# The router's low-rank product contracted over 128 rows with zeros instead of over 64

## The edit

B is laid out once, on partitions 0 to 63, for all 32 feature blocks; the lower 64 partitions of B's tile and of `mids` are zeroed by GpSimd, and the delta matmul takes all 128 partitions of both. The second copy of `mids` goes, and the waits count it no more. B's tile has twice the columns, and the program is built with a DMA scratch size of 8192.

```diff
-    nc = bass.Bass("TRN2", target_bir_lowering=False)
+    nc = bass.Bass("TRN2", target_bir_lowering=False, dynamic_dma_scratch_size=8192)
...
-    bc_in = nc.dram_tensor("bcat", [128, 2048], F32, kind="ExternalInput")
+    bc_in = nc.dram_tensor("bcat", [64, 4096], F32, kind="ExternalInput")
...
-    bcat = sb(st, "bcat_sb", [128, 2048], BF16)
+    bcat = sb(st, "bcat_sb", [128, 4096], BF16)
...
 def pe_delta(t, k):
         if k == 0:
             t.wait_ge(d_bcat, 16)
-            t.wait_ge(s_mid2, 2 * NC)
+            t.wait_ge(s_zero, 2)
+            t.wait_ge(s_mid2, NC)
...
-        half = slice(64 * (nb // 16), 64 * (nb // 16) + 64)
-        t.matmul(p_pr[k % 2][:], bcat[half, (nb % 16) * 128:(nb % 16 + 1) * 128], mids[half, c * TC:(c + 1) * TC],
+        t.matmul(p_pr[k % 2][:], bcat[:, nb * 128:(nb + 1) * 128], mids[:, c * TC:(c + 1) * TC],
                  start=True, stop=True).then_inc(s_dl, 1)
...
 def dve_mid(v, c):
         v.tensor_copy(mids[0:64, ch], p_gm[0:64, 0:TC]).then_inc(s_mid2, 1)
-        v.tensor_copy(mids[64:128, ch], p_gm[0:64, 0:TC]).then_inc(s_mid2, 1)
...
 def pool_program(g):
         pool_load_w(g, 2)
-        g.dma_start(bcat[:], bc_in.ap()).then_inc(d_bcat, 16)
+        g.memset(bcat[64:128, :], 0.0).then_inc(s_zero, 1)
+        g.memset(mids[64:128, :], 0.0).then_inc(s_zero, 1)
+        g.dma_start(bcat[0:64, :], bc_in.ap()).then_inc(d_bcat, 16)
```

More of the change, by code:

```diff
@@ L265, in build_nc @@
     d_out = [sem(f"d_out{i}") for i in range(2)]
-    s_ws, s_wsum, s_kv = (sem(n) for n in ("s_ws", "s_wsum", "s_kv"))
+    s_ws, s_wsum, s_kv, s_zero = (sem(n) for n in ("s_ws", "s_wsum", "s_kv", "s_zero"))
     s_one, s_cs, s_csum, s_sum, s_ncol, s_wide, s_rep, s_mbf, s_xn, s_var, s_ln, s_rstd, s_trig = (
@@ L383, in pe_transpose_v @@
         if START > p >= 2:
-            t.wait_ge(s_mid2, 2 * VT_CNT[p] - 2)
+            t.wait_ge(s_mid2, VT_CNT[p] - 1)
         elif p < START:
@@ L1052, in _host_shared @@
     aw_blk = np.ascontiguousarray(aw.reshape(32, 128, NR).transpose(1, 0, 2).reshape(128, 32 * NR))
-    bcat = np.ascontiguousarray(
-        Bm.transpose(0, 2, 1).reshape(64, 2, 2048).transpose(1, 0, 2).reshape(128, 2048).astype(f32))
+    bcat = np.ascontiguousarray(Bm.transpose(0, 2, 1).reshape(64, 4096).astype(f32))
     consts = np.zeros((128, 256), f32)
```

## What the kernel has to compute

```python
xn = layernorm(x)
s  = attention(xn, Wq, Wk, Wv, Wo)       # 32 heads, 8 KV heads of 128, rope, causal
# router: 4 experts of rank 16, the two best by logits, softmax of their logits as gates
mid   = einsum('tf,erf->ter', xn, A)      # 4 x 16 = 64 values per token
delta = sum_e gates[:, e] * (mid[:, e] @ B[e].T) * 4.0
x = x + s * silu(delta)
```

## Baseline

| what | value |
|---|---|
| median of 3 runs | 3121.83 us (3121.71 to 3122.97) |
| span of the profiled execution, slowest core | 3121.0 us |
| spans of the 8 cores | 3117.5 to 3121.0 us |
| PE busy | 3064.6 us (98%) |
| PEld busy | 1673.5 us (54%) |
| DVE busy | 1808.8 us (58%) |
| ACT busy | 1544.1 us (49%) |
| POOL busy | 61.8 us (2%) |
| chain that ended last, share of PE | 94% |
| of it output matmuls, L508 | 28% |
| of it delta matmuls, L495 | 1% |

### Profiler output for the unedited kernel

One profiled execution on the slowest core, in us unless ns is written; L12 is line 12 of the kernel. 1 busy time (PEld: TensorE's weight loads), 2 busy tenths in 40 slices (PEclk: granted clock), 3 DMA queues, 4 the chain that ended last, 5 costly groups with the idle time before them and its releaser, 6 DMA issues.

```text
span 3121.0 us, 64132 instructions; the slowest of 8 cores (3117.5 to 3121.0 us)
## 1 busy us (share of the span) xinstructions
PE 3064.6 (98%) x21648; PEld 1673.5 (54%) x21648; DVE 1808.8 (58%) x4169; ACT 1544.1 (49%) x3034; POOL 61.8 (2%) x120
## 2 busy tenths in 40 slices
PE   7899999999999999999999999999999999999999
PEld 4655555555555555555555555555444444444444
DVE  2777777777777777777777777787411111111111
ACT  0056777767777777767777776777400000000000
POOL 2000000000000000000000000000000000000000
PEclk8999999999999999999999999999999999999999
DMA  9811111111111111111111111127343443443441
GB/s 156 143 27 30 37 37 37 35 25 37 36 37 35 37 25 35 37 37 37 31 29 35 37 38 35 23 45 255 85 112 100 112 113 100 110 115 98 112 115 68
DMA packets 72604, 206.63 MB, mean 66 GB/s; under 512 B 8288, under 2 KB 24288, under 8 KB 61408
## 3 DMA queue, kind: packets, MB, share of 16 engines
q0 software_dynamic: 16704, 102.87, 18.9%
q1 hardware_dynamic: 55584, 99.65, 9.2%
HBM read 255.55 MB, written 49.81 MB: 98 GB/s over the span
## 4 chain that ended last, share of the span: by engine, by line
PE 94%; ACT 2%; DMA 1%; issue 1%; DVE 1%; POOL 0%; ACTq 0%; DVEq 0%; POOLq 0%
PE pp L373 42%; PE pp L508 28%; PE p_pt L462 8%; PE p_o L481 7%; PE ps L448 7%; DMA wg<-Wblk 1%; PE pp L495 1%; ACT ptt L590 1%; PE pg L335 1%; ACT pr L603 1%; PE prt L336 0%; PE pv L388 0%; DVE negm L901 0%; PE p_rep L350 0%; DVE outst L923 0%
## 5 line engine op out<-in xcount | busy, mean ns | idle before, releaser
L373 PE MATMUL pp<-xn,wg 128*128 128x512 bf16 x6016 | 1536.4, 380 | 2.1 <-DVE qraw L691 2.1
L901 DVE TENSOR_REDUCE negm<-ps 128x1 f32<-128x1024 f32 (+7 forms) x768 | 701.7, 914 | 243.8 <-PE ps L448 189.1
L590 ACT COPY ptt<-p_pt 128x1024 bf16<-128x1024 bf16 (+7 forms) x768 | 585.9, 763 | 449.0 <-PE p_pt L462 445.6
L373 PEld LDWEIGHTS pp<-xn,wg 128*128 128x128 bf16 x6016 | 528.9, 98 | 382.8 <-issue 8.8
L508 PE MATMUL pp<-xn,wg 128*128 128x512 bf16 x2816 | 631.1, 379 | 0.6 <-ACT xn L618 0.4
L923 DVE TENSOR_TENSOR outst<-pp,ost 128x512 f32<-128x512 f32 x128 | 88.5, 692 | 703.2 <-PE pp L508 703.2
L603 ACT ACTIVATE pr<-ps,negm 128x1024 bf16<-128x1024 f32 (+7 forms) x512 | 479.6, 937 | 7.4 <-DVE negm L901 7.0
L637 ACT ACTIVATE ost<-pp 128x512 bf16<-128x512 f32 x120 | 71.6, 597 | 800.1 <-PE pp L495 800.1
L508 PEld LDWEIGHTS pp<-xn,wg 128*128 128x128 bf16 x2816 | 266.9, 98 | 321.8 <-issue 19.6
L462 PEld LDWEIGHTS p_pt<-const_sb,pr 128*128 128x128 bf16 x4352 | 302.0, 98 | 180.6 <-issue 20.1
L462 PE MATMUL p_pt<-const_sb,pr 128*128 128x128 bf16 x4352 | 368.3, 219 | 13.9 <-ACT ptt L590 8.5
(11 more groups left out here) (94 smaller groups left out, 1412.1 us busy)
## 6 DMA issues: line engine op xcount, KB each, us to landing
wg<-Wblk POOLq DMA_DIRECT2D x47, 1024.0 KB, 8.6
xs<-xT SPq DMA_DIRECT2D x128, 256.0 KB, 4.0
outT<-outst SPq DMA_DIRECT2D x128, 256.0 KB, 2.9
wg<-Wo_blk POOLq DMA_DIRECT2D x22, 1024.0 KB, 10.1
xn<-xC POOLq DMA_DIRECT2D x32, 512.0 KB, 66.9
OTs<-ost SPq DMA_DIRECT2D x124, 128.0 KB, 1.7
xn<-OTs SPq DMA_DIRECT2D x4, 3968.0 KB, 14.5
wgx<-Wo_blk POOLq DMA_DIRECT2D x10, 1024.0 KB, 10.2
```

The lines of the kernel that those rows point to most:

```text
L373: mm = t.matmul(p_pr[p % 2][:], weights(o)[:, hb * 128:(hb + 1) * 128], xn[c][:, hb * TC:(hb + 1) * TC], start=(hb == 0), stop=(hb == NHB ...
L590: a.copy(ptt[s % NPT][:, 0:n], p_pt[:, 0:n]).then_inc(s_teva, 1)
L901: v.tensor_reduce(negm[:, k:k + 1], p_s[s % 2][:, 0:nb * 128], AX.X, ALU.max, negate=True).then_inc(s_max, 1)
```

## On the chip

The edit saved 0.84% of the run time.

The changed kernel takes 3096.2 us and the kernel before, run beside it, 3122.5 us (medians of six executions each). The ratio of the two kernels is 0.9916, with a 95% interval of 0.9901 to 0.9932: about 26 us less.

What follows compares the result with a forecast made beforehand. The prediction took TensorE to bound the kernel where the change acts; hiding both loads at 128 deltas saves 128 x 0.20 = 25 us, so 3121.8 - 25 = 3097 us, range 3093 to 3109 (3109 if only one is hidden).

Steps and rivals of the forecast that it cites:

- slack everywhere else: Output stage: matmuls follow one another without a pause, while the transfers and the other engines have slack.
- The sum: Around each delta in the output stage: both weight loads become hidden, 0.20 us per delta, 128 deltas, 25 us.
- the tile boundary: Between output tiles: the next matmul waits for semaphores and takes other weights, yet starts 0.22 us later, no loss.
- The rival: Gaps belong to the delta's place or operands, not its rows, and stay; part of the slower case, chance 0.04.
- one weight load, about 0.1 us, that is not hidden: At each of the two changes between 64 and 128 rows around a delta, about 0.1 us shows.
- The zeros: Delta matmul on 128 rows: its time goes with its columns, so the zeros cost nothing there.
- What was counted as zero: Four VectorE copies go and two GpSimd memsets come in the start-up, long before the first delta; both count zero.
- The feared slowdown of the loads of x: Smaller DMA scratch lets GpSimd issue 32 loads less far ahead: 0.5 us each, 3138 us; slower case, chance 0.04.

## Afterwards

### Why the prediction was right, and where its picture was too simple

The main cause of the measured outcome is the change of TensorE between 64 rows and 128 rows. The delta, the router's one matmul per output tile, ran on 64 rows among output matmuls on 128, so that the change came twice per delta. With the delta alone put back on 64 rows the kernel took 3121.5 us, as before the change; with 128 rows it takes 3096 us. That is about 25.5 us for 128 deltas, 0.20 us each, all on the engine that bounds the kernel.

**What bounds.** The prediction took the output stage as bound by TensorE alone, with slack everywhere else. That held: TensorE's busy time fell by 27.2 us and the span of the slowest core by 26.7 us (3121.0 to 3094.3). In 400 us of this stage the kernel before and then the changed one show (busy us and instructions of PE, PEld, DVE, ACT and POOL, then TensorE's granted clock, the DMA engines' busy share and GB/s):

```profile
2280.00:2680.00 400.00, 400.00 (x1801) 171.22 (x1800) 76.13 (x110) 32.84 (x55) 7.39 (x14) 1.00 0.41 106
2280.00:2680.00 400.00, 400.00 (x1855) 181.38 (x1854) 77.52 (x112) 34.04 (x57) 7.42 (x14) 1.00 0.49 111
```

TensorE is busy without a break in both, at the same granted clock of 1.00, and carries 54 matmuls more after the change; no other engine nears its limit.

**The size.** The sum was 128 x 0.20 = 25 us, from starts of matmuls that were 0.31 and 0.32 us apart around the delta and 0.216 us elsewhere. After the change they are 0.22 and 0.21 us, so both gaps went, and a tile takes 7.13 us instead of 7.33. The forecast was 3097 us.

**That the rows are the reason.** The prediction put the gaps down to the number of rows because the tile boundary, with its semaphores and its change of weight buffer, shows none. The rival was that they belong to the delta's place and operands; it falls, since the same statement in the same place on 64 rows brings them back (0.31 and 0.32 us, 3121.5 us in all) and on 128 or 96 rows does not (0.21 to 0.22 us; 3096 us with 128 rows, 3094.8 to 3096.5 us with 96). Nor does every 64-row matmul cost more: with the 64-row delta issued twice in a row the second started 0.23 us after the first, and the kernel took 0.21 us more per delta.

**What a gap consists of.** The prediction called each gap "one weight load, about 0.1 us, that is not hidden". Its size fits that, but the records do not show a matmul that waits for its load: at both changes the load and its matmul start within 0.01 us of each other, and both come 0.09 to 0.10 us later than the pitch allows. With two 64-row deltas in a row the second's load did start under the first, 0.22 us ahead of its matmul. So, by the records, what a change holds up is the start of load and matmul together. The Trainium skill, "TensorEngine Tiling (Array Packing)", Tiling Modes, Key Properties, says that changing the tiling mode, not just the tile, drains TensorE; the trace agrees in where the gaps lie, at 128 to 64 rows and at 64 to 128 and not at 64 to 64, and gives the price, 0.09 to 0.10 us for each change. No experiment tells a drain of 0.09 us from an exposed load of the same length, since none changed the one without the other. One place in the start-up speaks against the load: where the columns change from 128 to 64, the loads are recorded with 106 to 110 ns, against 92 ns for the delta's on 64 rows, and the first matmul still comes 0.30 us after the one before, no later than the delta did. That is a comparison of two places and not a test, so what fills a gap stays open.

**The zeros.** The prediction counted the 64 more rows as free. A delta's weight load took 98 ns on 128 rows, hidden under the matmul before it, and its matmul's distance to the next was no longer than that of its neighbours. On 64 rows the load took 92 ns (kernel before, ns min/median/max):

```profile
L495 PEld LDWEIGHTS pp<-mids,bcat_sb x128: 92/92/93, 2143.6 to 3103.9; 64*128 64x128 bf16 x128
```

The Trainium skill, "TensorE: Matmul & The Clock Gate", LDWEIGHTS (loading the stationary operand), says that the time of a load goes with its columns and not with the rows. As to the rows, the 92 and 98 ns agree within 6 ns. As to the columns, this trace differs: the loads of 64 columns in the start-up, which overlap one another, are recorded with 106 to 110 ns, and those of 128 columns with 98 ns.

**What was counted as zero.** The four VectorE copies that went, the two memsets (3.51 and 1.80 us, while GpSimd had nothing due for 116 us) and the smaller DMA scratch together are worth nothing measurable: the kernel with all of them but a 64-row delta came to 1.0000 of the time before (0.9984 to 1.0017). The feared slowdown of the loads of x, worth 0.5 us each, did not come: they landed in 65.4 us instead of 66.9, and the last 16 of them were issued from 12.62 us on instead of 12.59.

### What to carry to other kernels

In a stream of 128-row matmuls that bounds a kernel, one matmul with 64 rows cost 0.20 us more than its own pitch, through the two changes around it; zeros up to 96 or 128 rows removed that, with the zeros written once. Where 64-row matmuls must stay, putting them next to each other pays the two changes once for the group; this was measured for a group of two. To find such a place, look at the distance of starts and at the weight load's lead over its matmul: 0.01 us of lead instead of 0.21 us marked it here, while the busy share showed 98% either way.

### What the runs showed of the hardware that was not expected

A matmul on 96 rows ran like one on 128 rows, with no gap around it: starts 0.22 us apart on both sides. Before the run either outcome seemed possible.

The start-up has a change of the other kind, 64 columns of weights instead of 128, and it looks alike. TensorE's timeline of the changed kernel, where `pe_mid` transposes the intermediate, and all weight loads of that line (ns min/median/max, first and last start):

```profile
79.02 1.03 PE L373 MATMUL pp<-xn,wg 128*128 128x512 bf16 x4
79.97 0.25 PEld L357 LDWEIGHTS pgm<-const_sb,gm 128*64 128x64 bf16 x4 [0.42 <-issue]
79.97 0.41 PE L357 MATMUL pgm<-const_sb,gm 128*64 128x128 bf16 x4
...
80.32 0.23 PE L335 MATMUL pg<-xn 128*128 128x128 bf16 x1
...
L357 PEld LDWEIGHTS pgm<-const_sb,gm x16: 106/110/110, 80.0 to 173.8; 128*64 128x64 bf16 x16
```

The last 128-column matmul starts at 79.02 + 1.03 - 0.38 = 79.67, and the first with 64 columns 0.30 us later, where 0.216 us is the pitch. Its load does not start ahead of it. It happens four times in the run, and no experiment touched it.
